# Attention scores from matmuls of 64 rows by 64 columns, in place of 64 by 128

### What does this kernel compute?

```python
# per core: x is [2048, 1024] f16; 16 heads of 64
xn = layernorm(x)
q = heads((xn @ wq.T + bq) * 64 ** -0.5); k = heads(xn @ wk.T + bk); v = heads(xn @ wv.T + bv)
scores = einsum('bhtd,bhsd->bhts', q, k)
attn = softmax(scores + causal_mask)
s = einsum('bhts,bhsd->bhtd', attn, v) @ wo.T + bo
g = silu(xn @ weight.T + pooled(xn) @ disha)
out = x + s * g
```

### Which lines change?

Each score matmul is replaced by two, one for keys 0 to 63 of the tile and one for keys 64 to 127, which write PSUM partitions 0 to 63 and 64 to 127 of the same bank. The order within a unit is: first half of head 0, first half of head 1, second half of head 0, second half of head 1. The semaphore is incremented once per unit, by the last matmul, as before. All else is as it was.

```diff
                     for i, (u, sc, off) in enumerate(units):
                         if u >= 2:
                             pe.wait_ge(s_exp, u - 1)
-                        for h in range(2):
-                            ins = pe.matmul(PSS[:, 2 * i + h, off:512],
-                                            KT[64 * h:64 * h + 64, p, sc * NP:(sc + 1) * NP],
-                                            QA[tc][64 * h:64 * h + 64, p, off:512], start=True, stop=True)
+                        for half in range(2):
+                            k = sc * NP + 64 * half
+                            for h in range(2):
+                                ins = pe.matmul(PSS[64 * half:64 * half + 64, 2 * i + h, off:512],
+                                                KT[64 * h:64 * h + 64, p, k:k + 64],
+                                                QA[tc][64 * h:64 * h + 64, p, off:512], start=True, stop=True)
                         ins.then_inc(s_s, 1)
```

### What does the profiler show before the change?

The page is one execution under the profiler, slowest core; times in us unless marked ns, Lnnn a source line. Parts: engine busy times, 40 slices in busy tenths (PEclk is TensorE's granted clock), DMA queues, the critical chain, the costliest instruction groups (busy, mean ns, idle before and its releaser), DMA issues.

```text
span 581.7 us, 9555 instructions; the slowest of 8 cores (575.6 to 581.7 us)
## 1 busy us (share of the span) xinstructions
PE 519.4 (89%) x2688; PEld 207.9 (36%) x2688; DVE 222.9 (38%) x335; ACT 398.0 (68%) x495; POOL 122.1 (21%) x157
## 2 busy tenths in 40 slices
PE   2889989889979898899999999999998998999896
PEld 1334433333324343333333333433342333333242
DVE  4447566455311230452022212113110635545625
ACT  2256667767655876787688887677748887888650
POOL 0433332221110211011011111010100332252215
PEclk9989999999989999999999999999999999999899
DMA  7933244043111110111010103110205222223113
GB/s 167 282 105 103 91 145 146 19 154 119 37 37 36 38 55 0 55 38 36 1 38 1 42 32 107 39 37 37 74 0 163 72 91 75 91 73 109 61 50 146
DMA packets 17488, 43.68 MB, mean 75 GB/s; under 512 B 2336, under 2 KB 2336, under 8 KB 17056
## 3 DMA queue, kind: packets, MB, share of 16 engines
q1 hardware_dynamic: 17440, 43.07, 23.7%
HBM read 34.67 MB, written 8.39 MB: 74 GB/s over the span
## 4 chain that ended last, share of the span: by engine, by line
PE 62%; ACT 14%; issue 11%; DVE 8%; DMA 3%; POOL 1%; ACTq 0%; SPq 0%; DVEq 0%; POOLq 0%
PE PSF L556 34%; PE PSS L568 10%; PE PSO L586 10%; ACT PT L732 9%; PE PSO L588 7%; DVE QA L696 2%; DVE QA L695 2%; DMA xfirst<-x 2%; DMA wo_sb<-wo 1%; ACT Rb L742 1%; ACT Rb L741 1%; ACT Rb L744 1%; DVE Vp L638 1%; DVE QA L655 1%; PE PSS L556 1%
## 5 line engine op out<-in xcount | busy, mean ns | idle before, releaser
L732 ACT ACTIVATE PT<-PSS,neg 128x1024 f16<-128x1024 f32 (+1 forms) x320 | 299.3, 982 | 110.0 <-PE PSS L568 106.7
L761 POOL TENSOR_TENSOR PT<-PT,tri_sb 128x256 f16<-128x256 f16 x128 | 88.2, 699 | 424.8 <-ACT PT L732 421.0
L556 PE MATMUL PSF<-XG,wqk 128*128 128x512 f16 x512 | 126.2, 383 | 3.9 <-DVE Vp L638 2.2
L586 PE MATMUL PSO<-PT,Vp 128*128 128x512 f16 (+1 forms) x320 | 111.5, 353 | 11.2 <-DVE QA L696 8.9
L568 PE MATMUL PSS<-QA,KT 64*128 64x512 f16 (+3 forms) x640 | 99.4, 353 | 24.4 <-ACT PT L732 17.7
L588 PE MATMUL PSO<-PT,Vp 128*128 128x512 f16 (+1 forms) x320 | 108.9, 350 | 0.0
L556 PEld LDWEIGHTS PSF<-XG,wqk 128*128 128x128 f16 x512 | 49.0, 98 | 58.6 <-issue 7.0
L638 DVE TENSOR_TENSOR Vp<-PSF,bvb 128x512 f16<-128x512 f32 x32 | 22.1, 691 | 117.7 <-PE PSF L556 117.6
L556 PE MATMUL PSF<-wv_sb,XG 128*128 128x512 f16 x256 | 65.9, 384 | 1.1 <-DVE Vp L638 0.7
L568 PEld LDWEIGHTS PSS<-QA,KT 64*128 64x128 f16 x640 | 27.3, 93 | 109.2 <-issue 107.9
L649 DVE TENSOR_SCALAR KT<-PSF,bqk 128x512 f16<-128x512 f32 x32 | 24.0, 750 | 92.4 <-PE PSF L556 92.1
(11 more groups left out here) (39 smaller groups left out, 268.4 us busy)
## 6 DMA issues: line engine op xcount, KB each, us to landing
wqk<-wqk SPq DMA_DIRECT2D x32, 512.0 KB, 3.4
xin<-x SPq DMA_DIRECT2D x24, 256.0 KB, 3.2
out<-esb SPq DMA_DIRECT2D x24, 256.0 KB, 2.0
wbuf<-wT SPq DMA_DIRECT2D x16, 256.0 KB, 3.3
wv_sb<-wv SPq DMA_DIRECT2D x2, 1024.0 KB, 12.3
wo_sb<-wo SPq DMA_DIRECT2D x1, 2048.0 KB, 8.7
out<-elast SPq DMA_DIRECT2D x8, 256.0 KB, 2.4
xfirst<-x SPq DMA_DIRECT2D x4, 256.0 KB, 4.8
```

Source lines behind the costliest of these rows:

```text
L556: ins = pe.matmul(ps(n), l, r, start=ec == 0, stop=ec == ECH - 1)
L586: pe.matmul(PSO[:, 0, off:512], Vp[:, sc, p, 0:128], PT[u % 6][:, 0, off:512], start=first, stop=last)
L732: act.activation(PT[u % 6][:, :, off:512], PSS[:, 2 * t[2]:2 * t[2] + 2, off:512], AF.Exp, bias=neg2[:], scale=0.125).then_inc(s_exp, 1)
L761: pool.tensor_tensor(a, a, tri2, ALU.mult).then_inc(s_mask, 1)
```

### How long did it take before?

| | |
|---|---|
| time, median of 3 runs | 583.13 us (581.75 to 584.07) |
| fastest of these runs, beside the span in the profile | 581.75 us, 581.7 us |
| TensorE matmul busy | 519.4 us, 89% of the span, 2688 matmuls |
| weight loads busy (they overlap the matmuls) | 207.9 us, 2688 loads |
| ScalarE busy | 398.0 us, 68% |
| VectorE, GpSimd busy | 222.9 us, 122.1 us |
| chain that ended last | PE 62%, ACT 14%, issue 11%, DVE 8%, DMA 3% |
| granted TensorE clock, mean of a core | 0.991 to 0.999 |

### Faster or slower?

Run time stayed within half a per cent, up by 0.48%.

The kernel with the change takes 585.61 us (584.68 to 587.34) against 582.98 us (581.75 to 584.07) for the kernel before, measured beside it: a ratio of 1.0048, with a 95% interval of 1.0029 to 1.0067. It is slower by 2.6 us, clear of the noise, where 7 us were forecast.

What follows compares the result with a forecast made beforehand. TensorE was taken to bound the kernel where the change acts, busy for 89% of the span. 583 us plus about 6 us for 640 further loads and matmuls made 589, stated as 590 us, 8 times in 10 between 582 and 632.

Steps and rivals of the forecast that it cites:

- TensorE bounds the kernel there, and what is added to it is added to the end: Where the scores are made: TensorE is busy for 89% of the span, so added work reaches the end almost in full.
- The four quarters of a unit stream side by side: Score matmuls of a unit: four quarters lie on separate parts of the array, so only issue is paid, about 6 us.
- The rival, one pass after the other: Score matmuls: second halves queue behind first on the same 64 rows, 58 us, time 625 to 640 us; one chance in five.
- A further load with its matmul steps by about 9 ns, and 640 of them are 6 us: TensorE's queue at the scores: each of 640 added loads with its matmul costs about 9 ns, about 6 us together.
- A load of 64 columns is shorter than one of 128: Exposed start of each of 160 score groups: some 30 ns shorter each, giving 578 us; faster by over 0.5%: 0.09.
- The exponential is not delayed more than that: The exponential after the scores: delayed by no more than the about 6 us of further loads and matmuls.

### Why was the prediction right in its direction and wrong in its size?

The kernel with split scores takes 585.61 us against 582.98 us, slower by 0.48% (0.29% to 0.67%). The main cause is the weight load at the head of each of the 160 groups of scores: a load of 64 columns is slower than one of all 128. By the steps below it takes about 27 ns, 0.42 ns a column, where the full one takes about 13 ns, and at the entry into a group nothing hides it: the loads begin together with the group's first matmuls, after 0.42 us of an idle loader. Here are the measured steps, in ns, of groups of two units of 512 columns, the second right behind the first, in the kernels of this study (commonest values; loads: from the first unit's first load to the second's).

```
score matmuls               loads   2nd unit begins   next product
64x128, two a unit            15          226              538     kernel before
64x64, four a unit            28          240              558     the change
64x64, two a unit             28          240              552     second halves left out
64x32, eight a unit           27          226              558     quarters (eight loads, 3.3 ns apart)
64x48, four a unit            22          233              552     48 of 64 columns
64x112, two a unit            48          260              572     unsplit, 112 of 128 columns
```

From 48 to 64 to 112 columns the second unit begins 7 and then 20 ns later: 16 and 48 columns at 0.42 ns, one column per cycle of 2.4 GHz, the clock level that the granted 0.99 to 1.00 stands for. The load steps say the same: 22, 28 and 48 ns are 20, 27 and 47 ns by that rate and 1 to 2 ns more. By the same rate 32 columns give 240 - 13 = 227 ns, and 226 was measured; 128 columns would give 267 ns, and 226 was measured as well. A load of all 128 columns therefore costs what one of 32 does, about 13 ns, and every partial load measured is charged column by column. The Trainium skill says so from the other side: TensorEngine Tiling (Array Packing), Restrictions, lists the fast weight load among what column tiling disables, and TensorE: Matmul & The Clock Gate, in Weight-path perf modes, has it on when the number of weights is 128. The runs agree with both: in the split kernels the two rules say the same, since every load there has fewer than 128 columns, and the unsplit kernel with 112 columns, whose mean load went from 93 to 121 ns, bears out the second by itself.

The traces also hold a test of the load within one group. In 16 groups of each kernel (two a core) TensorE had been waiting before the group, and the load of head 0 began 30 or 31 ns ahead of its matmul, while that of head 1 began only 1 to 5 ns ahead. The steps from the first matmul of a head to its next, in ns:

```
load        head 0 (load ahead)   head 1 (load not ahead)
64x128           215                    226
64x64            215 to 217             240
64x48            215 to 217             233
64x32            215                    226
64x112           231                    260
```

Where the load is ahead, its length drops out of the step, except for the 47 ns of 112 columns, which 30 ns don't cover. Where it is not ahead, the step is the load and 512 columns at 2.4 GHz: 27 + 213 = 240 ns. So the matmul is recorded as begun, but streams only once its weights are in.

**Where the 2.6 us go.** A full group whose second unit follows at once grew by 20 ns up to its next product: about 14 ns are the longer first load, and 6 to 7 ns are two further matmul starts, behind the last turn. It begins 3 ns sooner after the filler. For 160 groups that would be 17 ns x 160 = 2.7 us. Of the 64 groups of a core whose second unit waits, half grew by 29 ns or more and a quarter by under 10 ns, since there the next product waited for something else. Summed over all groups of a core the traces give 3.1 us more up to the next product and 0.7 us less before the group, 2.4 us (medians of the eight cores). With the second halves left out, and so the number of matmuls of before, the ratio was 1.0032 (1.0011 to 1.0053), the 14 ns stayed, and the sum up to the next product was 1.8 us in place of 3.1: the length of the load is the larger part of the change's cost, the further matmuls are about 1.3 us of it. With 32 columns in each matmul, twice as many matmuls as in the change, the ratio was 1.0055 (1.0030 to 1.0081). There a full group was no longer than in the change, the shorter load making up for the further starts, but one whose second unit waits grew by 48 ns in place of 29.

**"TensorE bounds the kernel there, and what is added to it is added to the end": right for a cost of this size.** The group's busy time rose by 3.6 us and the kernel by 2.6 us. It does not hold for a large one: where the two halves were put on the same columns, TensorE's busy time rose by 45.9 us, its idle time fell by 18.2 us, and the kernel ended at 611 us, 28 us later and not the 42 to 57 us that I had put for that case.

**"The four quarters of a unit stream side by side": right.** They start at 0, 3, 7 and 10 ns, and a group of two units takes 0.56 us in place of 0.54. The rival, one pass after the other, is what happened when both halves were put on the same columns: 0.98 us a group in place of 0.56. TensorE: Matmul & The Clock Gate of the Trainium skill, in Part 3 on packing small matmuls, puts the step between matmuls of different tiles at about 4 ns; here it is 3.3 ns.

**"A further load with its matmul steps by about 9 ns, and 640 of them are 6 us": the step that failed.** The prediction priced the change as this one term, and it was wrong in three ways. I divided the time of four loads less that of one by three, 27 ns over three, as if they stood at even distances. They start at 0, 3, 15 and 18 ns: two kinds of step, 3 ns between the heads of a unit and 12 ns where the second unit's weights follow on the same rows. A further matmul steps by 3.3 ns. And I charged it for each of the 640, while where the second unit follows at once only those behind the last turn are paid, two a group; where it waits, all four are. That is between 1 and 1.5 us by count (320 to 450 starts of 3.3 ns), and 1.3 us by the kernel with the second halves left out in 143 of the groups. Third, the length of the load by its number of columns had no term in the sum: 14 ns in each of 160 groups, or 2.2 us. With the two terms in its place, less the 3 ns that a group begins sooner (0.5 us), the 6 us become 3.0 us, against 2.6 us measured. That the direction came out right is in part luck: the term that the prediction had is worth 1.3 us, 0.2% of the time, and the larger part came from an effect of which it had assumed the opposite sign. The time lies inside the stated range of 582 to 632 us, and the slowdown of 0.48% within the 0.5% to which the prediction gave a chance of 0.21, not beyond it, to which it gave 0.70.

**"A load of 64 columns is shorter than one of 128" (the way to a faster kernel): wrong in sign.** It is 11 ns longer in the page (104 against 93 ns), and 14 ns longer at the turn. The scores of the kernel before don't show this, since they have only full loads.

**"The exponential is not delayed more than that": right.** Its waits for the scores went from 106.7 to 109.6 us over 320 units, less than 6 us, and its own time is unchanged (299.3 and 299.8 us). The page's line for it in the kernel before:

```profile
L732 ACT ACTIVATE PT<-PSS,neg 128x1024 f16<-128x1024 f32 (+1 forms) x320 | 299.3, 982 | 110.0 <-PE PSS L568 106.7
```

What stays open: why the loads of a group's first matmuls don't run ahead during the filler before them, as the loads within a group do, was not tested. Why a group with partial loads begins 3 ns sooner after the filler is not known.

### What carries over to other kernels?

Splitting a matmul by output columns into parts of the array is nearly free as long as the parts have columns of their own, but here, where the rows were already shared out, it gained nothing, and it gave up the fast load. Keep the stationary operand at all 128 columns where its load can't run ahead of its matmul, as at the entry into each group of scores here: such an entry pays its load in full, by the steps above about 13 ns for 128 columns, 27 for 64, 47 for 112. To price further instructions inside a group, look which of them something waits for: those behind the last turn to the next operation, and those of a unit whose end another engine awaits. Don't multiply by all of them.

### What did the runs show of the hardware that was not expected?

- A weight load of fewer columns can be slower: by the pages a load takes 93 ns on average for 64x128, 121 where most are 64x112, 104 for 64x64, 97 where most are 64x48, and only 64x32 is below the full one, with 89.
- Sixteen score matmuls of 64x32 take the same 0.56 us as eight of 64x64 where the second unit follows at once; in flight together, they start 3.3 ns apart.
- A kernel that left out one eighth of the score columns, without any split, became slower by 0.59% (0.42% to 0.76%).
- The first matmul of a group is in most groups recorded as begun 1 to 5 ns after its load's start; the load's length shows only as a late second unit (240 ns for 64 columns), and not where the load was 30 ns ahead (215 to 217 ns).
